# Two copies of xk in PSUM: written by TensorE's doubling matmul, or by two ScalarE activations

### Which function is being tuned?

```python
for idx, (W, b) in enumerate(params):          # W0 (39,39,128), W1 and W2 (39,64,128)
    z = jnp.einsum('bhd,bkd,hks->bsd', x0, xk, W) + b[None, :, None]
    z = jax.nn.relu(z)
    if idx != n_layers - 1:
        half = z.shape[1] // 2                 # 64
        xk = z[:, :half, :]
        direct.append(z[:, half:, :])
    else:
        direct.append(z)
logit = jnp.sum(jnp.concatenate(direct, axis=1), axis=-1)
...
h = jnp.maximum(h @ W_top1 + b_top1, 0.0)
h = jnp.maximum(h @ W_top2 + b_top2, 0.0)
y = h @ W_top3
```

### Which lines change?

ScalarE applies the activation twice and writes each result straight into PSUM, once on partitions 0 to 63 and once on 64 to 127. The matmul with `twice`, its matrix, its semaphores and its place between the groups of `contract` are gone. Row k of copy j is now on partition 64 j + k instead of 2 k + j; the weights' rows and the source pattern of the `x0_bcast` loads follow. `wt1_ctx` and `context_now`, which shared a tensor with the single copy, get tensors of their own.

```diff
-        two_halves = sb("two_halves", [P, COLS + P])
-        xk_once, twice = two_halves[HALF:P, 0:COLS], two_halves[HALF:P, COLS:]
-        wt1_ctx, context_now = two_halves[0:CONTEXT, 0:HID1], two_halves[0:CONTEXT, COLS:]
+        wt1_ctx = sb("wt1_ctx", [CONTEXT, HID1])
+        context_now = sb("context_now", [CONTEXT, P])
...
                 pairs = x0_bcast[:, k * PIECE:k * PIECE + n, :].rearrange("p c n -> p (c n)")
-                sp.dma_start(pairs, source(i, first, q, [[0, HALF], [PIECE * COLS, 2], [1, n * COLS]]))\
+                sp.dma_start(pairs, source(i, first, q, [[PIECE * COLS, 2], [0, HALF], [1, n * COLS]]))\
                     .then_inc(bcast_loaded[k], 16)
...
-                        act.dma_start(w[j:P:2, k * PIECE:k * PIECE + n, :], by_field[:, first:first + n, :])\
+                        act.dma_start(w[j * HALF:(j + 1) * HALF, k * PIECE:k * PIECE + n, :], by_field[:, first:first + n, :])\
                             .then_inc(cin_w_loaded, 16)
-                act.dma_start(w[1:P:2, CHUNKS - 1, :], by_field[:, ALONE, :]).then_inc(cin_w_loaded, 16)
+                act.dma_start(w[HALF:P, CHUNKS - 1, :], by_field[:, ALONE, :]).then_inc(cin_w_loaded, 16)
...
                 act.wait_ge(product_used, contracted)
-                nc.scalar.activation(xk_once, z_of(q)[0:HALF, :], ACT.Relu,
-                                     bias=bias[layer][0:HALF, :]).then_inc(xk_once_ready[layer + 1], 1)
+                for to in range(2):
+                    last = nc.scalar.activation(xk[layer + 1][to * HALF:(to + 1) * HALF, :], z_of(q)[0:HALF, :],
+                                                ACT.Relu, bias=bias[layer][0:HALF, :])
+                last.then_inc(xk_ready[layer + 1], 1)
...
-            def feed_twice(layer, tile):
-
-                pe.wait_ge(xk_once_ready[layer], tile + 1)
-                nc.tensor.matmul(xk[layer][:, :], twice, xk_once, start=True, stop=True).then_inc(xk_ready[layer], 1)
-
-            def contract(i, layer, tile, q, feed_after=None, feed_layer=None, feed_tile=None):
+            def contract(i, layer, tile, q):
...
-                    if group.g == feed_after:
-                        feed_twice(feed_layer, feed_tile)
...
                     if next_zeroth:
-                        contract(i, next_zeroth, tile + 1, q + 1, 0, 2, tile)
-                    else:
-                        feed_twice(2, tile)
+                        contract(i, next_zeroth, tile + 1, q + 1)
...
-                    if next_zeroth:
-                        contract(i, second_layer, tile, q, 2, 1, tile + 1)
-                    else:
-                        contract(i, second_layer, tile, q)
+                    contract(i, second_layer, tile, q)
```

More of the change, by code:

```diff
@@ L316, in build @@
         z_evac = [sem(f"z{l}_evac") for l in range(3)]
-        xk_once_ready = [None, sem("xk1_once_ready"), sem("xk2_once_ready")]
         xk_ready = [None, sem("xk1_ready"), sem("xk2_ready")]
         w_twin_loaded = sem("w_twin_loaded")
-        twice_loaded = sem("twice_loaded")
         summed_10 = sem("summed_10")
@@ L334, in _ @@
             sp.dma_start(ident[:], t["ident"]).then_inc(ident_loaded, 16)
-            sp.dma_start(twice, t["twice"]).then_inc(twice_loaded, 16)
             def store_x0t(i, pairs_used=None):
@@ L395, in loads @@
                             sp.wait_ge(h1_ready, i)
-                        sp.dma_start(context_now, t["context_t"][i, :, :]).then_inc(context_loaded, 16)
+                        sp.dma_start(context_now[:], t["context_t"][i, :, :]).then_inc(context_loaded, 16)
                     if last and q == TILES - 1:
@@ L506, in _ @@
             act.dma_start(wt1_2[:], t["W_top1"][P:2 * P, :]).then_inc(mlp_w_loaded, 16)
-            act.dma_start(wt1_ctx, t["W_top1"][2 * P:, :]).then_inc(mlp_w_loaded, 16)
+            act.dma_start(wt1_ctx[:], t["W_top1"][2 * P:, :]).then_inc(mlp_w_loaded, 16)
             act.dma_start(wt2[:], t["W_top2"].rearrange("(c p) n -> p c n", p=P)).then_inc(mlp_w_loaded, 16)
@@ L531, in _ @@
                 at = place[layer, CHUNKS - 1]
-                act.dma_start(w_hi[1:P:2, at, :].bitcast(fp32), w_lo[1:P:2, at, :].bitcast(fp32))\
+                act.dma_start(w_hi[HALF:P, at, :].bitcast(fp32), w_lo[HALF:P, at, :].bitcast(fp32))\
                     .then_inc(w_twin_loaded, 16)
@@ L863, in dense_1 @@
                 parts = [(wt1_10[:, :], logit_10[:, :]), (wt1_2[:, :], logit_2[:, :]),
-                         (wt1_ctx, context_now)]
+                         (wt1_ctx[:, :], context_now[:, :])]
                 for m in range(HID1 // P):
@@ L890, in _ @@
             pe.wait_ge(w_twin_loaded, 16 * 2)
-            pe.wait_ge(twice_loaded, 16)
             contract(None, START[0], 0, 1)
-            feed_twice(1, 0)
             def work(i, first=False, last=False):
@@ L944 @@
     give("ident", np.eye(P, dtype=np.float32))
-    give("twice", np.repeat(np.eye(HALF, dtype=np.float32), 2, axis=1))
     give("context_t", np.asarray(inputs["dense_ctx"]).reshape(BLOCKS, P, CONTEXT).transpose(0, 2, 1))
```

### What did one profiled run look like?

How to read it: one execution, slowest core, us unless ns; L and a number is a source line. 1 busy time by engine, 2 the same in 40 slices (tenths; PEclk the granted TensorE clock), 3 DMA queues, 4 the chain that set the end, 5 groups by cost and what they waited for, 6 DMA issues and landing times. The chain is left out here.

```text
span 2678.6 us, 32475 instructions
## 1 busy us (share of the span) xinstructions
PE 2550.2 (95%) x8896; PEld 1594.6 (60%) x8896; DVE 2248.3 (84%) x2042; ACT 1289.1 (48%) x1504; POOL 2131.1 (80%) x1300
## 2 busy tenths in 40 slices
PE   0699999999999999999999999999999999999998
PEld 0365666656566565666656566666666656566665
DVE  1589889888888989889898888979889798888985
ACT  1255445545545545445445445545445455445543
POOL 6698787887888888788888888888788888876654
PEclk9999999999999999999999999999999999999998
DMA  4757656566556657656566656657656666656641
GB/s 86 196 163 214 186 152 206 144 192 209 157 182 206 165 163 215 176 160 206 148 192 206 170 172 203 183 150 209 194 149 199 166 186 194 194 158 192 208 133 56
DMA packets 122511, 471.41 MB, mean 176 GB/s; under 512 B 26091, under 2 KB 57966, under 8 KB 82227
## 3 DMA queue, kind: packets, MB, share of 16 engines
q1 hardware_dynamic: 93456, 461.31, 57.0%
q0 software_dynamic: 19968, 5.15, 2.1%
q10 hardware_dynamic: 9059, 4.60, 0.7%
HBM read 463.30 MB, written 7.61 MB: 176 GB/s over the span
## 5 line engine op out<-in xcount | busy, mean ns | idle before, releaser
L432 POOL TENSOR_TENSOR product_lo<-products,product_hi 128x1024 fp32r<-128x1024 f32 (+1 forms) x640 | 1524.1, 2396 | 376.6 <-ACT product_hi L559 371.6
L713 DVE TENSOR_TENSOR products<-xk,x_bcast 128x1024 f32<-128x1024 f32 x1024 | 1210.3, 1214 | 326.5 <-PE xk L818 239.9
L559 ACT CAST product_hi<-products 128x1024 fp32r<-128x1024 f32 (+1 forms) x640 | 669.9, 1049 | 969.4 <-DVE products L713 909.7
L838 PE MATMUL z_bank<-products,w_whole 128*128 128x512 f32 (+2 forms) x2176 | 1015.9, 594 | 2.8 <-DVE products L713 2.8
L846 PE MATMUL z_bank<-product_hi,w_hi 128*128 128x512 f32 (+1 forms) x1920 | 952.5, 496 | 22.8 <-ACT product_hi L559 22.6
L424 POOL DMA_INDIRECT gathered_x<-in_tbl,ids_now x624 | 602.2, 965 | 141.2 <-issue 124.9
L848 PE MATMUL z_bank<-product_hi,w_lo 128*128 128x512 f32 (+1 forms) x1792 | 705.6, 394 | 0.0
L852 PE MATMUL z_bank<-product_lo,w_hi 128*128 128x512 f32 (+1 forms) x1920 | 606.3, 397 | 30.3 <-POOL product_lo L432 30.0
L838 PEld LDWEIGHTS z_bank<-products,w_whole 128*128 128x128 f32 (+2 forms) x2176 | 408.3, 189 | 335.0 <-issue 284.7
L846 PEld LDWEIGHTS z_bank<-product_hi,w_hi 128*128 128x128 f32 (+1 forms) x1920 | 362.0, 189 | 289.5 <-issue 180.5
L852 PEld LDWEIGHTS z_bank<-product_lo,w_hi 128*128 128x128 f32 (+1 forms) x1920 | 354.1, 188 | 143.5 <-POOL product_lo L432 61.9
(11 more groups left out here) (31 smaller groups left out, 569.0 us busy)
## 6 DMA issues: line engine op xcount, KB each, us to landing
x_bcast<-x0t_scratch SPq DMA_DIRECT2D x256, 1024.0 KB, 11.4
x_pair<-x0t_scratch SPq DMA_DIRECT2D x128, 546.0 KB
x_bcast<-x0t_scratch SPq DMA_DIRECT2D x64, 768.0 KB, 9.5
x_pair<-x0t_scratch SPq DMA_DIRECT2D x64, 468.0 KB
x_bcast<-x0t_scratch SPq DMA_DIRECT2D x64, 256.0 KB, 9.7
x_stack<-x0t_scratch SPq DMA_DIRECT2D x192, 78.0 KB
gathered_x<-in_tbl,ids_now POOLq DMA_INDIRECT x624, 5.1
x0t_scratch<-x0t SPq DMA_DIRECT2D x16, 256.0 KB
```

The source lines that it names most:

```text
L432: nc.gpsimd.tensor_tensor(product_lo[0:r, at, 0:group.n, :], product_of(i, group, group.c, group.n), product_hi[0:r, at, 0:group.n, :].bit ...
L559: nc.scalar.copy(product_hi[0:r, at, 0:group.n, :], product_of(i, group, group.c, group.n))\
L713: last = nc.vector.tensor_tensor(product_of(i, group, c, n), a.unsqueeze(1).broadcast_to([r, n, COLS]), b, ALU.mult)
L838: last = nc.tensor.matmul(z_now, w_whole[0:r, place[which, c], :], product_of(i, group, c, 1)[:, 0, :], start=(c == 0), stop=(ends and c = ...
```

### How fast was the old version?

| | before |
|---|---|
| time, median of 3 runs | 2678.36 us (2676.57 to 2678.51) |
| profiled execution, its own time | 2680.71 us |
| its span | 2678.6 us |
| TensorE (PE) busy | 2550.2 us, 95% |
| VectorE (DVE) busy | 2248.3 us, 84% |
| GpSimd (POOL) busy | 2131.1 us, 80% |
| ScalarE (ACT) busy | 1289.1 us, 48% |
| TensorE weight loads (PEld) busy | 1594.6 us, 60% |
| moved by DMA | 471.41 MB, mean 176 GB/s |
| mean granted TensorE clock | 0.996 of full speed |

### What happened to the run time?

New time over old: 2.884, so slower.

| | before | after |
|---|---|---|
| time, median of 4 runs | 2678.44 us (2676.57 to 2680.87) | 7724.19 us (7723.07 to 7725.77) |
| ratio to before, 95% interval | | 2.884 (2.879 to 2.889) |
| span of the profiled execution | 2678.6 us | 7721.3 us |
| TensorE busy | 2550.2 us, 95% | 3069.1 us, 40% |
| VectorE busy | 2248.3 us, 84% | 2267.7 us, 29% |

The kernel became 5046 us slower. First the page of the kernel after: its queue of sync-engine loads (packets, MB, share of 16 engines' span), and the groups that answer to the earlier trace rows and the multiplications that read the loads.

The account below looks back on a forecast made before the run. The prediction took x0_bcast loads, cut from 16 DMA engines to 2, to bound the kernel: 99.6 us of loading plus about 14 us without loads per tile, 64 x 113.6 = 7270 us. It predicted 7250 us, 6100 to 8900.

Parts of the forecast that it names:

- The mechanism: x0_bcast loads: spread over DMA engines by outermost dimension, 2 blocks instead of 64 rows, so 16 engines fall to 2.
- the way of the change: Whole kernel: slower, chance 0.81, against faster 0.17 and same 0.02.
- the sum: Whole kernel: 64 tiles of 113.6 us, 99.6 us of loading and about 14 us more each, give 7270 us.
- The step that decided: x0_bcast loads: their new source order, 2 blocks of 64 rows, decides the time, by a fall to 2 engines.
- Two engines at 25 GB/s each, 99.6 us per tile: x0_bcast loads: two engines need 99.6 us for a tile's 4.98 MB, where a tile took 41.8 us.
- 14 us per tile without a load in flight: Each tile: about 14 us with no piece free to load, during last products, zeroth layer, xk wait and second-layer products.
- The other way it saw: x0_bcast loads: still on 16 engines, 161 GB/s at 54% busy, matmul time saved, 2545 us; chance of faster 0.17.
- ScalarE had room for the second activation: ScalarE: busy 48% of the span, takes a second 681 ns activation for each of 128 feeds, about 87 us.

### Why was the prediction right, and where its terms were off?

The main cause of the slowdown is one line: the order of the two outer dimensions in the source of the `x0_bcast` loads. In the old kernel that line alone gave 7711 us, in the changed kernel putting it back gave 2613 us; the change as a whole took 7724 us, and the kernel before 2678. (In the two runs with one line moved, fields meet other fields' weights; the amount of work is the same.) With 64 repeats outermost a load ran on all 16 DMA engines at 401 GB/s, with 2 blocks outermost a share of 0.14 of the engines was busy and it ran at 53 GB/s. With each load made as two loads of 64 partitions, 64 repeats outermost, the share was 0.93 again. The Trainium skill, "DMA: Bandwidth & Descriptors", on why a DMA increments its semaphore by 16, gives the rule, the largest count up to 16 that divides both slowest dimensions, here 2; the 0.14, 2.2 engines, agrees.

The prediction was 7250 us, 6100 to 8900, rounded from 7270: 64 tiles of 99.6 us, in which two engines load, and 14 us, in which nothing is loaded. The mechanism and the way of the change came out; the measured 7724 us are 454 us above the sum.

- **The step that decided, right.** The prediction put the time down to the loads and not to the compute engines. VectorE's wait for them is 5169 us after, 46 us before.
- **Two engines at 25 GB/s each, 99.6 us per tile: nearly right.** The rate was taken as 401 GB/s over 16 engines. Measured were 26.5 GB/s each, 19.8 us per 1024 KB and some 94 to 95 us for a tile's five pieces, if the two engines do nothing else (the 256 KB of the field without a partner, which the sum left out, are in it).
- **14 us per tile without a load in flight: the size is right, the contents are not quite.** From the last piece's arrival to the next issue it is 14.1 us. The estimate counted a wait for xk in it. VectorE was busy for 13.41 of 13.50 us in that stretch, and its waits for xk in the whole kernel are 68.3 us, about 1 us a tile.
- **The loads of the zeroth layer's operands: left out.** `x0_pair` and `x0_stack`, 1.8 MB a tile, are issued in the 3.4 us ahead of the next first piece and use the same engines. So that piece takes 30.3 us and not 19.8: for some 10 us after its issue a share of 0.5 to 0.8 of the engines was busy, then 0.15, and it landed 20 us later. With these 10.5 us the sum is about 120 us a tile and not 113.6. The faster engines had taken 5 us off, so two errors partly cancel. The missing 7 us a tile, 64 times, are what parts the sum's 7270 from 7724 us.
- **The other way it saw, loads still on 16 engines and 2545 us: too low.** It took off the 143.7 us of the doubling matmuls and gave about 10 back. With the loads on 16 engines and ScalarE's copies the kernel took 2613 us, 65 us less than before. Two things were mis-sized. First, the doubling passes overlap the other matmuls: without them TensorE's busy time in the trace before would be 2424.2 of 2550.2 us, 126 us less, and it was 2425.4 us when they were gone. Second, TensorE's idle time grew by 55.5 us: on VectorE's products from 2.8 to 37.6 us, on GpSimd's low parts from 30.0 to 40.9 us, on ScalarE's high parts from 22.6 to 32.5 us. VectorE's own wait for the loads doubled, 46 to 102 us, although the sync engine's loads took the same time of the DMA engines (57.0% of 2678.6 us, 58.3% of 2609.3 us). A likely reason, not tried, is that the tile is shorter (40.8 us for 41.8) and must hold the same loads.
- **ScalarE had room for the second activation.** It added 82.7 us of busy time, and ScalarE is busy for 1371.8 us of 2609.3. What it costs by itself wasn't tried; it can have a share in the waits above.

### What carries over to other kernels?

When a data layout is changed, look at what it does to the outermost dimension of each load, on both sides: a size of 2 cost a factor of 7.5 in rate here, with not a byte more to move. The obvious repair, one load for each half of the partitions, gets the engines back but only half the rate, since loads of 64 partitions ran at 221 GB/s; it made the kernel 3245 us. And look at what a layout buys before paying to leave it. The layout in which neighbouring partitions hold the two copies needs a matmul that is busy for 144 us, and it allows loads that use 16 engines and 128 partitions. Taking the matmul out gained 65 us where the loads stayed as they were, and half loads cost 537 us. Whether another pattern loads the new layout whole and on 16 engines wasn't tried.

### What did the runs show of the hardware?

- Loads to 64 partitions at a time landed at 221 GB/s with a share of 0.93 of 16 engines busy (mean of that window 199 GB/s), loads to 128 moved 401 GB/s. A packet of 8192 bytes took 612 ns in the first and 313 ns in the second. Busy engines are not a sign of full rate.
- 128 rows read from one address landed as fast as 64 repeats of two addresses: median 12.9 us for 1024 KB either way.
- A load confined to two engines doesn't make them slower: 311 ns for a packet of 8192 bytes, 313 ns with all 16 at work.
- The granted TensorE clock averaged 0.60 in a stretch in which TensorE was busy 19.4 of 70 us, between its levels of 1.2 and 2.4 GHz. The mean of the matmuls that contract whole products in fp32 rose from 594 to 746 ns. It can have cost little: TensorE waited for products all the same, and in the 14 us in which VectorE's work and not a load sets the time, VectorE was busy for 13.41 of 13.50 us.
